# A convolution, attention and mixture-of-experts block on one core: another order of layer norm and transpose work inside the attention steps

## What was changed

It moves calls inside the steps. First layer norm (`ahead`): the copies out of tile n - 2 stand at the head of a step on ScalarE and VectorE instead of behind the statistics and factors, and TensorE turns tile n - 1 back after the fourth convolution product instead of before it. Second layer norm (`along`) in mixed passes: x1 is turned at the head of the next step (`late` 3) instead of at a step's end, rows are turned back and logits made before the third product, ScalarE copies the turned rows between the two denominators, and at the pass's end the last addition to x1 stands before the statistics. Passes that aren't mixed keep their `along` order.

```diff
 # attention_pe, a step n
                 convolve(0, 1)
                 if n + 1 < NB:
                     numerators(2 * n + 2)
+                if along:
+                    along[0](n)
                 convolve(0, 1)
                 if ahead is not None:
                     ln_turn(pe, ahead, n)
-                if along and not mixed(half, b):
-                    along[0](n)
                 if n:
                     project(n - 1)
+                if along and mixed(half, b):
+                    along[1](n)
                 convolve(0, 1)
                 if n + 1 < NB:
                     numerators(2 * n + 3)
+                if along and not mixed(half, b):
+                    along[1](n)
+                convolve(0, 1)
                 if ahead is not None and n:
                     ln_back(pe, ahead, n - 1)
-                if along:
-                    along[1](n)
-                convolve(0, 1)
                 turn_back(n)
-                if along and mixed(half, b):
-                    along[0](n)
 # second_half_pe
                 def along_first(n):
-                    if 0 <= n - 2 < NB:
-                        turn(n - 2)
+                    late = 3 if mixed(1, b) else 2
+                    if 0 <= n - late < NB:
+                        turn(n - late)
 # attention_act, a step n
                 if ahead is not None:
+                    if n >= 2:
+                        ln_out_act(act, ahead, n - 2)
                     ln_deviation(act, ahead, n)
+                if along and mixed(half, b):
+                    along[0](n)
                 if n + 1 < NB:
                     denominators(2 * n + 3)
                 if ahead is not None:
-                    if n >= 2:
-                        ln_out_act(act, ahead, n - 2)
                     ln_norm(act, ahead, n)
                 if along:
-                    along(n)
+                    along[1](n)
 # second_half_act
-                def along(n):
-                    works = (turned_out, n - 5), (deviation, n - 3), (normalise, n - 3)
-                    if mixed(1, b):
-                        works = (deviation, n - 3), (normalise, n - 3), (turned_out, n - 4)
+                def along_first(n):
+                    if 0 <= n - 4 < NB:
+                        turned_out(n - 4)
+
+                def along_then(n):
+                    works = (deviation, n - 3), (normalise, n - 3)
+                    if not mixed(1, b):
+                        works = ((turned_out, n - 5),) + works
...
                 for n in range(NB, NB + DEPTH):
-                    along(n)
+                    if mixed(1, b):
+                        along_first(n)
+                    along_then(n)
 # attention_dve, a step n, and behind the last step
                 if ahead is not None:
+                    if n >= 2:
+                        ln_out_dve(dve, ahead, n - 2)
                     ln_stats(dve, ahead, n)
...
                     ln_factors(dve, ahead, n)
-                    if n >= 2:
-                        ln_out_dve(dve, ahead, n - 2)
                 evacuate(1)
-            if along:
+            if along and not mixed(half, b):
                 along[0](NB - 3)
             add(NB - 1)
             if along:
+                if mixed(half, b):
+                    along[0](NB - 3)
                 along[1](NB - 3)
```

More of the change, by code:

```diff
@@ L1151, in along @@
                             work(m)
-                attention_act(act, 1, b, evacuate, None if earlier is None else lambda: gates(earlier), along=along)
+                attention_act(act, 1, b, evacuate, None if earlier is None else lambda: gates(earlier), along=(along_first, along_then))
                 for n in range(NB, NB + DEPTH):
-                    along(n)
+                    if mixed(1, b):
+                        along_first(n)
+                    along_then(n)
                     evacuate(1)
```

## What the kernel has to compute

```python
x = x + _L0_conv_ref(_ln_c(x), ...)       # layer norm over channels, then attention, residual
t = _to_tokens(x)
t = t + _L0_ffn_ref(_ln_t(t), ...)        # layer norm of tokens, top-2 of 16 experts, residual

# inside _L0_conv_ref: qkv = 1x1 conv; agg = 5x5 depthwise conv, grouped 1x1 conv
ms = concatenate([qkv, agg])              # 16 heads of qkv (half 0), 16 heads of agg (half 1)
kv = einsum('bhnd,bhne->bhde', relu(k), v_with_ones)
out = einsum('bhnd,bhde->bhne', relu(q), kv)
out = out[..., :-1] / (out[..., -1:] + EPS)
out = conv1x1(out, w_proj) * scale + bn_beta
```

## Baseline

| what | value |
|---|---|
| median of 3 runs | 1618.29 us (1611.15 to 1619.23) |
| profiled execution, its own time | 1623.79 us |
| its span | 1622.0 us |
| PE, DVE, ACT, POOL busy | 81%, 41%, 37%, 36% of the span |
| chain that ended last, by engine | PE 53%, POOL 12%, issue 11%, DMA 7%, DVE 7% |
| granted TensorE clock, mean | 0.918 |

### One profiled run, no edit

One profiled execution on the slowest core, in us unless ns is written; L12 is line 12 of the kernel. 1 busy time (PEld: TensorE's weight loads), 2 busy tenths in 40 slices (PEclk: granted clock), 3 DMA queues, 4 the chain that ended last, 5 costly groups with the idle time before them and its releaser, 6 DMA issues.

```text
span 1622.0 us, 28005 instructions
## 1 busy us (share of the span) xinstructions
PE 1320.1 (81%) x7417; PEld 968.6 (60%) x7418; DVE 670.2 (41%) x1896; ACT 599.7 (37%) x1295; POOL 585.6 (36%) x648
## 2 busy tenths in 40 slices
PE   2776969988898999899898777548888889999944
PEld 2364644545454564565456575338877779999832
DVE  3445462225321411441545656444333334444465
ACT  2344451214231221341243444225544445656500
POOL 3222002000000000000374677757777776666600
PEclk9989999999999999999999778569999999999955
DMA  6781524853367758455856312523323233332298
GB/s 58 130 242 53 144 71 134 243 178 109 94 207 230 246 182 262 119 181 160 264 155 208 114 49 86 168 65 102 99 85 87 84 87 92 86 87 81 64 303 318
DMA packets 228408, 232.24 MB, mean 143 GB/s; under 512 B 59625, under 2 KB 193439, under 8 KB 227310
## 3 DMA queue, kind: packets, MB, share of 16 engines
q1 hardware_dynamic: 211438, 197.49, 42.5%
q0 software_dynamic: 16896, 33.86, 6.2%
HBM read 128.96 MB, written 103.61 MB: 143 GB/s over the span
## 4 chain that ended last, share of the span: by engine, by line
PE 53%; POOL 12%; issue 11%; DMA 7%; DVE 7%; SPq 5%; ACT 4%; DVEq 0%; POOLq 0%; ACTq 0%
PE ps L836 19%; PE ps L955 9%; POOL rows_dram L589 9%; PE ps L849 4%; PE ps L965 4%; PE ps L726 3%; PE ps L760 3%; POOL expert_out L602 2%; PE ps L742 2%; DMA arena<-expert_out 2%; SPq L350 2%; PE ps L712 2%; DMA arena<-conv_in 2%; PE ps L716 2%; ACT arena L675 2%
## 5 line engine op out<-in xcount | busy, mean ns | idle before, releaser
L589 POOL DMA_INDIRECT rows_dram<-arena x256 | 252.4, 986 | 642.2 <-DVE arena L1452 556.5
L836 PE MATMUL ps<-arena 128*128 128x512 f32 x768 | 370.6, 608 | 17.2 <-DMA arena<-conv_in 17.2
L602 POOL DMA_INDIRECT expert_out<-arena x272 | 268.1, 985 | 118.2 <-issue 100.7
L955 PE MATMUL ps<-arena 128*128 128x128 f32 x2176 | 269.2, 278 | 0.0
L955 PEld LDWEIGHTS ps<-arena 128*128 128x128 f32 x2176 | 255.9, 193 | 1.3 <-issue 0.5
L836 PEld LDWEIGHTS ps<-arena 128*128 128x128 f32 x768 | 138.3, 194 | 139.5 <-issue 121.1
L1541 DVE TENSOR_TENSOR arena<-arena,ps 128x512 f32<-128x512 f32 x136 | 93.6, 688 | 244.6 <-ACT arena L1169 244.6
L1174 ACT COPY arena<-arena 128x512 f32 x272 | 168.2, 618 | 62.1 <-DMA rows_dram<-arena 28.9
L1169 ACT ACTIVATE arena<-ps 128x512 f32<-128x512 f32 x136 | 81.2, 597 | 177.3 <-PE ps L955 176.4
L965 PE MATMUL ps<-arena 128*128 x1088 | 144.0, 276 | 0.4 <-issue 0.4
L742 PEld LDWEIGHTS ps<-arena 128*128 128x128 f32 x512 | 79.0, 199 | 90.6 <-DVE arena L1236 47.1
(11 more groups left out here) (160 smaller groups left out, 1584.2 us busy)
## 6 DMA issues: line engine op xcount, KB each, us to landing
conv_in<-arena SPq DMA_DIRECT2D x12, 2312.0 KB, 15.4
arena<-conv_in SPq DMA_DIRECT2D x96, 289.0 KB, 3.7
arena<-windows SPq DMA_DIRECT2D x192, 128.0 KB, 2.8
conv_out<-arena SPq DMA_DIRECT2D x96, 256.0 KB, 3.5
arena<-conv_out SPq DMA_DIRECT2D x12, 2048.0 KB, 10.9
arena<-rows_dram SPq DMA_DIRECT2D x272, 65.0 KB
arena<-expert_out SPq DMA_DIRECT2D x32, 512.0 KB, 6.0
arena<-in_x_dram SPq DMA_DIRECT2D x4, 2048.0 KB, 8.4
```

Of the source, the lines that this page charges most:

```text
L589: nc.gpsimd.indirect_dma_start(rows_dram[:, :], bass.IndirectOffsetOnAxis(ap=slot[:, b % 2, k, t:t + 1], axis=0), tokrows[:, b % 2, t], No ...
L602: nc.gpsimd.indirect_dma_start(expert_out[:, :], bass.IndirectOffsetOnAxis(ap=xrow[:, u, k, C:C + 1].bitcast(I32), axis=0), yr[:, u % YRIN ...
L836: product = nc.tensor.matmul(ps[:, g % 2, :], band[:, u, (2 * dx + dy) * PT * BW:(2 * dx + dy + 1) * PT * BW], grid[:, :, dy:dy + GA, dx:d ...
L955: last = nc.tensor.matmul(ps[:, 2 * (u % 2) + n // 2, at_col:at_col + 128], w_up[:, u % 2, k, n * 128:(n + 1) * 128], xt[:, u % 2, k], sta ...
```

## On the chip

The kernel now needs 1.7% less time.

The kernel after takes 1589.99 us, the median of 4 runs (1589.37 to 1590.84), against 1618.76 us before (4 runs, 1611.15 to 1620.27). The ratio is 0.9832 with a 95% interval of 0.9806 to 0.9859: 28.8 us less.

What follows compares the result with a forecast made beforehand. The prediction took TensorE's order to bound everything up to the first scatter of rows. Gains of 14, 6 and 8 us sum to 28 us, so 1618.3 - 28 = 1590 us, range 1578 to 1606.

Steps and rivals of the forecast that it cites:

- TensorE's order sets the path, and the gains arrive at the end: Up to the first scatter of rows, a TensorE stall moves the end one for one; the 28 us should arrive.
- The 1.6 us between factors and normalisation shrink to what VectorE needs, 0.9 us a step, over 8 steps, twice: 14 us: First two attentions: copies at the step's head let turning back follow the projection at once, gaining 14 us.
- Beside the convolution, in image 2's half 0 pass, the same wait, and a product ahead of the turning back helps too: 6 us: Third attention: waits of 3.1 us behind VectorE and 3.1 us behind ScalarE shrink, gaining 6 us.
- Copying the turned rows earlier takes most of the 3.8 us wait; the x1 turn, a step later, must still wait, so part remains: 4 us in each of two passes: Two second-half attentions sharing TensorE with the convolution: the attention output's turn waits less for ScalarE's copies, 8 us gained.
- Transfers, pressed into less time, may keep some: Transfers for the convolution, having less time, may keep some of the gain; no size given.
- Slower, if the copies ahead of the statistics land in the loop without freeing the turn: VectorE's 0.88 us of copies lengthen statistics, factors and normalisation in about 14 steps: 1630 us; chance of slower 0.03.

## Looking back

### Why the prediction was right in its sum, and where its steps missed

The main cause of the gain: copies of finished layer norm tiles stood late in the steps of VectorE and ScalarE, and TensorE stood still in front of the next tile's turning back until they were done, 8.6 us in image 1's half 0 pass before and 1.7 us after. Moving only these copies to the head of the step took the three half 0 passes that make the first layer norm from 52.9, 52.7 and 75.3 us to 46.9, 46.4 and 67.9 us, 19.6 us, of the 26.6 us that all five passes gained; the kernel as a whole gained 28.8 us, and 26.5 us when measured again, where the kernel before took 1626.1 us. The other 6.2 us of the passes came with the second layer norm's part, in the half 1 passes of images 0 and 1. The Trainium skill, "PSUM — Partial Sum Buffer", section "Engine vs sequencer instructions", says that ScalarE and VectorE run their queues strictly first in, first out, and that matmuls start and complete in program order. The traces agree: with VectorE's copies moved alone, the steps with its copies fell from 5.88 to 4.32 us, and those with ScalarE's kept their length, 5.53 us, and a 1.16 us wait.

**TensorE's order sets the path, and the gains arrive at the end.** Right. The passes gained 26.6 and 26.7 us in the two profiles of the whole change, the medians 28.8 and 26.5 us. That the first median came out at the forecast 1590 us is partly luck: three terms were mis-sized by 1.4, 1.9 and 1.8 us in both directions, and 2.2 us of the 28.8 us aren't found in the passes.

**The 1.6 us between factors and normalisation shrink to what VectorE needs, 0.9 us a step, over 8 steps, twice: 14 us.** The mechanism was right, and both factors of the term were off, in opposite directions, so that 14 us came near by luck. The 0.9 us doesn't follow from its own figures, as 1.6 us less 0.88 us in every second step is 1.16 us a step; and the 1.6 us stood only in the steps with VectorE's copies, against 1.2 us in those with ScalarE's (229.91 to 231.12). An inner step went from 5.50 and 5.88 us to 4.42 and 4.61 us. VectorE's 0.88 us ahead of the statistics seem to cost only the 0.2 us by which the two kinds of step now differ, as in the other kind the statistics wait 0.5 us for TensorE's turn anyway. But only five intervals between projections had the wait: from the second projection to the seventh of image 1's pass it was 28.65 us (210.38 to 239.03) and is 22.39 us (203.70 to 226.09), 1.25 us less for each, while the last one is 4.31 and 4.32 us. The first steps have no tile to copy out yet, and the last turn stands behind the loop. The term measured 6.2 + 6.4 = 12.6 us. TensorE now waits 6.1 us of image 1's pass for VectorE's division, 3.0 us before.

**Beside the convolution, in image 2's half 0 pass, the same wait, and a product ahead of the turning back helps too: 6 us.** It was 7.9 us: the term took the recorded waits of 3.1 and 3.1 us as the most that could go, and 1.1 us more went with the copies. In a step with a recorded wait of 1.05 us, the time from the matmuls ahead of the turning back to those behind it fell from 2.16 to 0.93 us, 1.23 us, as the matmuls now also overlap; six waits with 0.2 us more each make the 1.1 us. The product ahead of the turn hardly matters: the copies alone brought 7.3 us.

**Copying the turned rows earlier takes most of the 3.8 us wait; the x1 turn, a step later, must still wait, so part remains: 4 us in each of two passes.** The size is near, 3.2 and 4.6 us with the second layer norm's part alone, but the place of the x1 turn, which turns the residual sum for the second layer norm, was read wrongly, as what limits the gain. The gain needs its move: with the rows moved and the x1 turn left at the step's end, the turn waited up to 1.3 us a step for the normalisation that stands in that same step, and the two passes took 80.1 and 82.7 us against 79.7 and 83.7 us before. At the head of the next step it waits 0.4 us, once. In the whole change image 0's pass gained only 1.6 us, though its recorded waits fell by 3.2 us, from 6.3 to 3.1: TensorE's clock fell in its tail, where eight matmuls took 1.7 us longer than with that part alone. No term of the sum had that.

**Transfers, pressed into less time, may keep some.** No run shows that they did: the stretches with the two long load waits took 25.8 and 22.6 us in the first profile of the whole change and 29.1 and 26.1 us in the second, 28.8 and 24.9 us before, and 29.3 to 32.1 and 24.3 to 26.2 us with parts of it. This spread would hide a cost of 1 or 2 us.

**Slower, if the copies ahead of the statistics land in the loop without freeing the turn.** The turn was freed, so this fell at once: VectorE's copies alone gained 3.9 and 3.3 us in the first two passes.

What is left open: why the kernel with the second layer norm's part alone showed a median of only 5.4 us less (interval 0 to 6.2 us) when its passes were 7.8 us shorter. In its profile the first projection of the first half 1 pass, ahead of all that was changed, starts 4.7 us later than in the profile before (648.04 against 643.35 us), so single runs vary by as much; the kernel before ranged from 1619.8 to 1631.3 us in that comparison. That doesn't explain the medians.

### What to carry to other kernels

When an engine stands still for a copy, look where that copy stands in its own engine's order before asking whether the engine is busy: here ScalarE was busy 37% of the span and VectorE 41%, and moving their copies within the step was worth 19.6 us with no work taken away. Count the steps that really have the wait, which leaves out a pipeline's first and last, and after moving one consumer ask which instruction waits for the same producer next: moving the rows without the x1 turn lost 0.4 us in one pass and gained 1.0 us in the other. A recorded wait is not the most that can go with it: 1.23 us went for one of 1.05 us. And read a gain off the passes that were changed, as two profiled spans may differ by load waits that the change doesn't touch, 5.4 us here.

### What the hardware showed that was not expected

In both profiles of the whole change the granted TensorE clock fell to a mean of about 0.7 over 6 us in the tail of image 0's half 1 pass, behind two gaps of 1.14 and 0.78 us, and four convolution matmuls took 3.1 and 3.2 us instead of 1.9 us; the pass took 78.1 us in both, against 76.45 us with the second layer norm's part alone, where the same gaps in front of the same matmuls left the clock at 1.00. In the tail of image 1's half 1 pass of the whole change the same two gaps left it at 1.00 too, in both profiles. The Trainium skill, "TensorE: Matmul & The Clock Gate", section "What's actually happening", says that the clock has two states, 1.2 GHz after idle time and 2.4 GHz after busy time. A mean of 0.7 fits part of the stretch at each level, and a fall behind gaps fits too. But equal gaps tipped the clock in one place and not in three others, so the gaps alone don't explain it; what else does wasn't tried.
